# First transfers on one queue in order of need, and the mask product of the key sums on ScalarE: a graph attention layer on 8 cores

## The chip, the cores and the metric

The kernel runs on 8 cores of one Trainium2 chip (two dies, cores 0 to 3 and 4 to 7). No core talks to another: each computes two of the sixteen batches. The metric is the device time in microseconds of the slowest core. The engines of a core are TensorE (PE; its weight loads are a track of their own, PEld), VectorE (DVE), ScalarE (ACT), GpSimd (POOL) and SyncE (SP, which here only issues transfers).

## What is computed

```python
# x: (16, 512, 384), adj: (16, 512, 512), weights 384 x 384, 12 heads of 32
q = (x @ Wq.T).reshape(B, N, 12, 32)
k = (x @ Wk.T).reshape(B, N, 12, 32)
v = (x @ Wv.T + bv).reshape(B, N, 12, 32)
a = einsum('bnhd,bmhd->bhnm', q, k) * 384 ** -0.5 + adj[:, None]
pad_mask = all(a == 0, axis=-1)              # such rows give zeros
a = nan_to_num(softmax(where(pad_mask[..., None], -inf, a)))
o = einsum('bhnm,bmhd->bnhd', a, v).reshape(B, N, 384)
y = layernorm(x + o @ Wo.T + bo)
```

All of it is float32.

## The kernel before

**Numbers in two parts.** A float32 operand of a projection is kept as a rounded part (`_hi`) and the rest (`_lo`), and each product is three matmuls. ACT makes the high parts with a copy (`x_high_part`, L688; `w_high_part`, L684), DVE the low parts (`x_low_part`, L794; `w_low_part`, L789) of the x tiles and of the first three weight pieces, POOL those of weight pieces 3 to 5 (L371), by subtraction. Of x, transposed, there are three tiles of 128x512 (256 KB each). The weight pieces are, in the order of `W_PIECES`: 0 `wk_a` and 1 `wq_a` (the first 128 columns of Wk and Wq, 192 KB each), 2 `wk_b` and 3 `wq_b` (the rest, 384 KB each), 4 `wv_a` and 5 `wo_a` (576 KB each).

**The first transfers.** SP issues them on its queue one after the other: x tile 0, pieces 0, 1 and 2, adjacency tile 0, pieces 3 and 4, adjacency tile 1, the bias row, adjacency tiles 2 and 3. ACT issues x tiles 1 and 2 on its own queue (L741) before it does anything else.

**The head.** PE runs nine warm-up matmuls on a tile of zeros (L625). Then `first_pair` (L507) projects the first 128 columns of K and Q together, six matmuls for each of the three x tiles, eighteen in all, in two banks: it needs piece 0 for the first matmul and piece 1 for the second. Then come the second K chunk (L478, nine matmuls), `linear_sums` (L518, four tiny matmuls), the scores of units 0 to 2 (L555), the second Q chunk (nine matmuls), and the loop. ACT works in this order: x tile 0, pieces 0 and 1, x tiles 1 and 2, piece 2, high part of K chunk 0 (L706), piece 3, high part of Q chunk 0 (L709), piece 4, high part of K chunk 1, the first exponential. DVE: the low parts, K chunk 0, Q chunk 0, K chunk 1, the copy of the linear sums (L814), the first row maximum (L783), Q chunk 1.

**Key sums.** To find rows that are all zero, the kernel needs sums of the scores over the keys. The copy of L706 also sums each row of a K chunk into a column of `k_sum`. That column times `head_mask` (128x4: which rows belong to which of four heads) is `k_sum_heads`, the right operand of `linear_sums`. DVE makes that product in L803, right behind the low part of the K chunk (L800), after a wait for `lin_done`, so that the matmuls of the chunk before have read the buffer. There are six K chunks, so L803 runs six times.

**The loop.** Ninety-six units (2 batches x 3 groups x 2 halves x 4 heads x 2 row tiles), one per step s. At step s, PE makes the scores of unit s+3 (L561), transposes the weights of unit s in four matmuls (L572), and adds a piece of other work from the list `CHUNKS`: projections of the next groups, transposed reciprocals (L543), the output projection. The product with V goes in at fixed steps (L592). DVE takes row maxima with the adjacency added (`row_max`, L783), ACT exponentials (L692); both copy transposed weights from PSUM (L925 by DVE for the units in `VECTOR_UNITS`, L737 by ACT for the others). POOL makes further low parts, the spread of reciprocals, and adds the output bias to the residual (`add_bias`, L387, 128x1536). Each engine executes its own list in order. SP moves the parts of K and Q to `kq_stack` (L309) before each group.

Of the kernel before, what the change touches and what calls it, by code (L numbers as in the profile page):

```python
# [19 lines left out]
ALU = mybir.AluOpType  # L20
ACT = mybir.ActivationFunctionType
# [7 lines left out]
P = 128  # L29
# [5 lines left out]
G = D // P  # L35
A = P // HD
# [104 lines left out]
def wait(engine, semaphore, count):  # L141

    if count > 0:
        engine.wait_ge(semaphore, count)


def build(nc, x_t, x, adj, wk_a, wq_a, wk_b, wq_b, wv_a, wo_a, bv, bo, out):
    with ExitStack() as ctx:
# [10 lines left out]
        head_mask = sb("head_mask", [P, A])  # L159
# [3 lines left out]
        x_cols = sb("x_cols", [P, G, N])  # L163
# [11 lines left out]
        k_sum = sb("k_sum", [P, G])  # L175
        k_sum_heads = sb("k_sum_heads", [P, A], F32R)
# [38 lines left out]
        x_loaded = [sem(f"x_loaded{t}") for t in range(G)]  # L215
# [3 lines left out]
        warm_ready, cleared, ident_ready, mask_ready = sem("warm_ready"), sem("cleared"), sem("ident_ready"), sem("mask_ready")  # L219
        w_hi_ready, w_lo_by_vector, w_lo_by_pool = sem("w_hi_ready"), sem("w_lo_by_vector"), sem("w_lo_by_pool")  # L220
        x_hi_ready, x_hi_by_pool, x_lo_by_vector, x_lo_by_pool = sem("x_hi_ready"), sem("x_hi_by_pool"), sem("x_lo_by_vector"), sem("x_lo_by_pool")
        kq_done, kq_hi_ready, kq_lo_ready = sem("kq_done"), sem("kq_hi_ready"), sem("kq_lo_ready")
# [44 lines left out]
        @block.sync  # L267
        def _(sp):
            def load_w(i):
                src = (wk_a, wq_a, wk_b, wq_b, wv_a, wo_a)[i]  # L270
                sp.dma_start(w_raw(i), src).then_inc(w_loaded[i], 16)

            def load_x(b, t):
                if b:

                    sp.wait_ge(x_lo_by_vector, t + 1)
                sp.dma_start(x_cols[:, t, :], x_t[b, t * P:(t + 1) * P, :]).then_inc(x_loaded[t], 16)

            def load_adj(b, t):
                sp.dma_start(adj_rows[:, t, :], adj[b, t * P:(t + 1) * P, :]).then_inc(adj_loaded[t], 16)  # L280

            def load_adj_half(b, half):

                sp.wait_ge(max_done, UNITS * b - UNITS_H * (HALVES - 1 - half))
                for n2 in range(PER_HALF):
                    load_adj(b, half * PER_HALF + n2)

            def load_bias(rows, src, loaded):
                sp.dma_start(rows[:, :], src.rearrange("(o d) -> o d", o=1).broadcast_to([P, D])).then_inc(loaded, 16)

            def load_resid(b):
                if b == 0:

                    sp.wait_ge(w_lo_by_pool, len(W_PIECES) - W_BY_VECTOR)
                sp.dma_start(resid[:, b], x[b].rearrange("(t p) d -> p t d", p=P)).then_inc(resid_loaded, 16)

            def stack(b, g, between=None):


                n = G * b + g  # L300
                wait(sp, scores_done, UNITS_G * (n + 1 - STACK_SLOTS))

                sp.wait_ge(kq_lo_ready, 2 * n + 2)

                order = (2, 3, 0, 1) if (b, g) == (0, 0) else range(A)
                for a in order:
                    own = slice(HD * a, HD * a + HD)
                    for j, parts in enumerate(STACK_PARTS):
                        sp.dma_start(kq_stack[HD * j:HD * j + HD, n % STACK_SLOTS, a].bitcast(F32),  # L309
                                     kq_parts[own, n % KQ_SLOTS, parts].bitcast(F32)).then_inc(stack_loaded[g][a], 16)  # L310
                    if between and a == order[1]:
                        between()

            def store(b, t):
                sp.wait_ge(y_ready, NT * b + t + 1)
                sp.dma_start(out[b, t * P:(t + 1) * P, :], resid[:, b, t, :]).then_inc(stored, 16)

            load_x(0, 0)
            load_w(0)
            load_w(1)  # L320
            load_w(2)
            load_adj(0, 0)
            load_w(3)
            load_w(4)
            load_adj(0, 1)
            load_bias(bv_rows, bv, bv_loaded)
            for t in range(PER_HALF, NT):
                load_adj(0, t)

            def load_rest():  # L330
                load_w(5)
                load_bias(bo_rows, bo, bo_loaded)
                for t in range(G):
                    load_x(1, t)

            stack(0, 0)
            load_rest()
            stack(0, 1)
            load_resid(0)
            stack(0, 2)  # L340
            stack(1, 0, lambda: load_adj_half(1, 0))
            load_resid(1)
            load_adj_half(1, 1)
            stack(1, 1)
            stack(1, 2)
            for b in range(B):
                for t in range(NT):
                    store(b, t)

            sp.wait_ge(stored, 16 * NT * B)  # L350
# [329 lines left out]
        def _(act):  # L680
            def w_high_part(i):
                w, cols = W_PIECES[i]
                act.wait_ge(w_loaded[i], 16)
                nc.scalar.activation(w_hi[:, w, :, cols], w_raw(i), ACT.Copy).then_inc(w_hi_ready, 1)  # L684
# [10 lines left out]
            def chunk(kind, index, b, bank):  # L695
                n = G * b + index
                if kind == "k":
                    act.wait_ge(kq_done, 2 * n + 1)
                    if n >= KQ_SLOTS:

                        before, g = divmod(n - KQ_SLOTS, G)
                        for a in range(A):
                            act.wait_ge(stack_loaded[g][a], 16 * BLOCKS * (before + 1))
                        act.wait_ge(scores_done, DIRECT)
                        act.wait_ge(lin_done, n + 1 - KQ_SLOTS)
                    nc.scalar.activation(kt_hi[:, n % KQ_SLOTS, :], bank[:, :], ACT.Copy, accum_out=k_sum[:, index:index + 1]).then_inc(kq_hi_ready, 1)  # L706
                if kind == "q":
                    act.wait_ge(kq_done, 2 * n + 2)
                    nc.scalar.activation(qt_hi[:, n % KQ_SLOTS, :], bank[:, :], ACT.Copy, scale=SCALE).then_inc(kq_hi_ready, 1)  # L709
                if kind == "r":  # L710
                    take_recip(G * b + index, bank)
# [25 lines left out]
                nc.scalar.activation(pt[:, h % PT_SLOTS, a, :, n2 * P:(n2 + 1) * P],  # L737
                                     turn_bank[u % TURN_BANKS][:, :].rearrange("p (m n) -> p m n", m=NT), ACT.Copy).then_inc(pt_by_scalar, 1)

            for t in (1, 2):  # L740
                act.dma_start(x_cols[:, t, :], x_t[0, t * P:(t + 1) * P, :]).then_inc(x_loaded[t], 16)  # L741
            x_high_part(0)
            w_high_part(0)
            w_high_part(1)
            x_high_part(1)
            x_high_part(2)
            w_high_part(2)
            chunk("k", 0, 0, first_bank[0])
            w_high_part(3)
            chunk("q", 0, 0, first_bank[1])  # L750
# [25 lines left out]
        def _(dve):  # L776
# [19 lines left out]
            def chunk(kind, index, b, bank):  # L796
                if kind == "k":
                    dve.wait_ge(kq_hi_ready, 2 * (G * b + index) + 1)
                    slot = (G * b + index) % KQ_SLOTS
                    nc.vector.tensor_tensor(kt_lo[:, slot, :], bank[:, :], kt_hi[:, slot, :].bitcast(F32), ALU.subtract).then_inc(kq_lo_ready, 1)  # L800

                    wait(dve, lin_done, G * b + index)
                    nc.vector.tensor_tensor(k_sum_heads[:, :], head_mask[:, :], k_sum[:, index:index + 1].broadcast_to([P, A]),  # L803
                                            ALU.mult).then_inc(k_sum_ready, 1)
                if kind == "q":
                    dve.wait_ge(kq_hi_ready, 2 * (G * b + index) + 2)
                    slot = (G * b + index) % KQ_SLOTS
                    nc.vector.scalar_tensor_tensor(qt_lo[:, slot, :], bank[:, :], SCALE, qt_hi[:, slot, :].bitcast(F32),  # L808
                                                   ALU.mult, ALU.subtract).then_inc(kq_lo_ready, 1)
                if kind == "lin":  # L810
                    dve.wait_ge(lin_done, G * b + index + 1)
                    first = b * UNITS + index * UNITS_G
                    of_heads = bank[:, 0:UNITS_G].rearrange("p (h n a) -> p h a n", h=HALVES, n=PER_HALF)
                    nc.vector.tensor_copy(heads(lin[:, first:first + UNITS_G]), of_heads).then_inc(lin_read, 1)  # L814
                if kind == "v":
                    dve.wait_ge(bv_loaded, 16)
                    dve.wait_ge(v_done, NT * b + index + 1)
                    nc.vector.tensor_tensor(v_rows[:, index, :], bank[:, 0:D], bv_rows[:, :], ALU.add).then_inc(v_ready, 1)
                if kind == "o":
                    statistics(b, (index,), {index: bank})  # L820
# [111 lines left out]
            x_low_part(1)  # L932
            x_low_part(2)
            w_low_part(2)
            dve.wait_ge(mask_ready, A)
            for (kind, index), bank in zip(FIRST_CHUNKS[:4], first_bank):
                chunk(kind, index, 0, bank)
            row_max(0)
# [71 lines left out]
```

## Time and profile before

| | |
|---|---|
| median of 3 runs | 170.56 us (170.49 to 170.64) |
| the profiled execution | 170.76 us |
| span of its slowest core, core 0 | 169.0 us |
| spans of its eight cores | 166.2 to 169.0 us |
| PE, PEld busy | 156.5 us (93%), 116.0 us (69%) |
| DVE, ACT, POOL busy | 132.9 us (79%), 117.6 us (70%), 51.3 us (30%) |
| PE share of the chain that ended last | 85% |

The span counts from the first to the last instruction of a core; the profiled execution took 1.76 us more than the span of its slowest core. Lines "L12" are lines of the kernel. In a timeline, a row is the start in us, the duration, the engine, the line and the operation, out <- in, the count, and in brackets the idle time of the engine before it and what ended it. Instructions of an engine can overlap in the rows, so that the distance of two starts is what one costs in a row of several.

### The profile page before, as it was taken

How to read it: one execution, taken by the hardware profiler on the slowest of the kernel's cores; microseconds unless marked ns; L12 is line 12 of the kernel's file. 1: busy time of each engine (PE TensorE's matmuls, PEld its weight loads, DVE VectorE, ACT ScalarE, POOL GpSimd, SP SyncE). 2: the span in 40 equal slices, each digit the busy share in tenths (PEclk: the TensorE clock that was granted, in tenths of full speed). 3: DMA queues.
4: the chain of work that ended last, by engine and by line, in shares of the span. 5: the costliest groups of instructions: out<-in, count | busy, mean ns of one | idle time of the engine just before them, and what ended most of it. 6: DMA issues, size and time to landing. Idle time of an engine off the chain costs nothing.

```text
span 169.0 us, 3431 instructions; the slowest of 8 cores (166.2 to 169.0 us)
## 1 busy us (share of the span) xinstructions
PE 156.5 (93%) x1021; PEld 116.0 (69%) x1021; DVE 132.9 (79%) x336; ACT 117.6 (70%) x283; POOL 51.3 (30%) x91
## 2 busy tenths in 40 slices
PE   7289999999899997999999999999999999999960
PEld 2067779998656785755887759985579954967760
DVE  0260669989683999957889789989799997999792
ACT  3252539998996987866989487985859975996200
POOL 2000810000799593100412000870000585551112
PEclk9957999999999999999999999999999999999999
DMA  5896298999089400539808920000870012010022
GB/s 131 242 308 220 62 199 138 189 279 239 20 258 210 95 4 0 118 79 238 254 0 241 211 54 0 0 6 0 197 175 4 0 47 93 8 45 1 4 93 93
DMA packets 10386, 19.23 MB, mean 114 GB/s; under 512 B 1664, under 2 KB 4224, under 8 KB 10368
## 3 DMA queue, kind: packets, MB, share of 16 engines
q1 hardware_dynamic: 10080, 18.49, 43.4%
q10 hardware_dynamic: 288, 0.52, 1.2%
q8 instruction: 9, 0.15, 0.4%
q14 instruction: 9, 0.07, 0.1%
HBM read 8.00 MB, written 1.57 MB: 57 GB/s over the span
## 4 chain that ended last, share of the span: by engine, by line
PE 85%; DVE 4%; DMA 4%; ACT 2%; issue 1%; SPq 0%; POOLq 0%; POOL 0%; DVEq 0%; ACTq 0%
PE turn_bank L572 26%; PE chunk_bank L478 21%; PE o_bank L592 14%; PE score_bank L561 12%; DMA pt<-wq_a 4%; PE score_bank L478 3%; PE turn_bank L507 2%; PE chunk_bank L507 2%; PE chunk_bank L543 2%; PE score_bank L555 2%; DVE p_rows L783 1%; PE o_bank L478 1%; PE chunk_bank L518 1%; DVE k_sum_heads L803 1%; DVE kq_parts L808 1%
## 5 line engine op out<-in xcount | busy, mean ns | idle before, releaser
L692 ACT ACTIVATE p_rows<-p_rows,neg_max 128x512 f32<-128x512 f32 x96 | 68.6, 716 | 12.3 <-DVE neg_max L783 11.9
L783 DVE CUSTOM_DVE_ANT_0 p_rows<-score_bank,adj_rows 128x512 f32<-128x512 f32 x96 | 63.4, 681 | 0.0
L572 PEld LDWEIGHTS turn_bank<-ident,p_rows 128*128 128x128 f32 x384 | 45.9, 141 | 23.0 <-issue 8.3
L572 PE MATMUL turn_bank<-ident,p_rows 128*128 128x128 f32 x384 | 58.9, 275 | 1.1 <-ACT p_rows L692 1.1
L737 ACT ACTIVATE pt<-turn_bank 128x512 f32<-128x512 f32 x50 | 29.6, 593 | 16.9 <-PE turn_bank L572 16.5
L561 PE MATMUL score_bank<-kq_stack 96*128 96x512 f32 x92 | 40.3, 438 | 0.5 <-DVE neg_max L783 0.5
L925 DVE COPY pt<-turn_bank 128x512 f32<-128x512 f32 x46 | 31.7, 689 | 9.3 <-PE turn_bank L572 8.7
L592 PE MATMUL o_bank<-pt,v_rows 128*32 128x512 f32 (+1 forms) x224 | 24.6, 540 | 0.0
L561 PEld LDWEIGHTS score_bank<-kq_stack 96*128 96x128 f32 x92 | 17.4, 189 | 1.8 <-DVE neg_max L783 0.9
L692 ACT ACTIVATION_READ_ACCUMULATOR p_rows<-p_rows,neg_max 128x1 f32 x96 | 18.2, 190 | 0.0
L421 POOL TENSOR_TENSOR ot_lo<-o_cols,ot_hi 128x512 fp32r<-128x512 f32 x3 | 3.9, 1289 | 30.9 <-ACT ot_hi L728 30.9
L478 PE MATMUL chunk_bank<-xt_hi,w_hi 128*128 128x512 f32 x27 | 12.4, 459 | 0.3 <-DVE kq_parts L808 0.3
L421 POOL TENSOR_TENSOR xt_lo<-o_cols,xt_hi 128x512 fp32r<-128x512 f32 (+1 forms) x3 | 3.3, 1105 | 26.3 <-ACT xt_hi L728 26.3
L592 PEld LDWEIGHTS o_bank<-pt,v_rows 128*32 128x32 f32 x224 | 5.3, 108 | 8.6 <-issue 8.1
L478 PE MATMUL chunk_bank<-w_hi,xt_hi 128*128 128x384 f32 x27 | 10.7, 396 | 0.0
L478 PE MATMUL chunk_bank<-xt_hi,w_lo 128*128 128x512 f32 x27 | 10.7, 395 | 0.0
L478 PE MATMUL chunk_bank<-xt_lo,w_hi 128*128 128x512 f32 x27 | 10.6, 393 | 0.0
L800 DVE TENSOR_TENSOR kq_parts<-chunk_bank,kq_parts 128x512 fp32r<-128x512 f32 x6 | 4.1, 690 | 6.7 <-ACT kq_parts L706 6.5
L371 POOL TENSOR_TENSOR w_lo<-pt,w_hi 128x768 fp32r<-128x768 f32 (+1 forms) x2 | 4.5, 2246 | 15.3 <-ACT w_hi L684 15.3
L478 PE MATMUL chunk_bank<-w_lo,xt_hi 128*128 128x384 f32 x27 | 9.1, 337 | 0.0
L478 PE MATMUL chunk_bank<-w_hi,xt_lo 128*128 128x384 f32 x27 | 9.1, 337 | 0.0
L371 POOL TENSOR_TENSOR w_lo<-resid,w_hi 128x1152 fp32r<-128x1152 f32 x1 | 2.7, 2655 | 21.2 <-ACT w_hi L684 21.2
(111 smaller groups left out, 222.1 us busy)
## 6 DMA issues: line engine op xcount, KB each, us to landing
kq_stack<-kq_parts SPq DMA_DIRECT2D x72, 128.0 KB, 2.5
adj_rows<-adj SPq DMA_DIRECT2D x8, 256.0 KB, 5.9
resid<-x SPq DMA_DIRECT2D x2, 768.0 KB, 5.2
out<-resid SPq DMA_DIRECT2D x8, 192.0 KB, 1.9
x_cols<-x_t SPq DMA_DIRECT2D x4, 256.0 KB, 8.4
pt<-wv_a SPq DMA_DIRECT2D x1, 576.0 KB, 10.6
resid<-wo_a SPq DMA_DIRECT2D x1, 576.0 KB, 6.6
x_cols<-x_t ACTq DMA_DIRECT2D x2, 256.0 KB, 5.8
```

The source lines that it names most:

```text
L371: nc.gpsimd.tensor_tensor(w_lo[:, w, :, cols], w_raw(i), w_hi[:, w, :, cols].bitcast(F32), ALU.subtract).then_inc(w_lo_by_pool, 1)
L421: nc.gpsimd.tensor_tensor(lo[:, g, cols], o_cols[:, cols], hi[:, g, cols].bitcast(F32), ALU.subtract).then_inc(o_lo_ready, 1)
L478: last = pe.matmul(dst, left[i][:, t, left_cols], right[j][:, t, right_cols], start=(t == 0 and i == j), stop=(t == G - 1 and i == 1))
L507: last = pe.matmul(bank[:, :], weight(w)[part][:, t, 0:P], x_part[:, t, :], start=(t == 0 and part == 0 and x_part is xt_hi), stop=(t == G ...
L561: pe.matmul(bank[:, :], q_stack[:, slot, a, rows], k_stack[:, slot, a, :], start=True, stop=True).then_inc(scores_done, 1)
L572: last = pe.transpose(turn_bank[u % TURN_BANKS][:, m * P:(m + 1) * P], p_rows[:, u % SLOTS, m * P:(m + 1) * P], ident[:, :])
L592: last = pe.matmul(o_bank[a * HD:(a + 1) * HD, sum_cols(i)], v_rows[:, m, head:head + HD], keys, start=(m == 0), stop=(m == NT - 1), tile_ ...
L692: nc.scalar.activation(p_rows[:, u % SLOTS, :], p_rows[:, u % SLOTS, :], ACT.Exp, bias=neg_max[:, u:u + 1], scale=-1.0, accum_out=row_sum[ ...
L737: nc.scalar.activation(pt[:, h % PT_SLOTS, a, :, n2 * P:(n2 + 1) * P], turn_bank[u % TURN_BANKS][:, :].rearrange("p (m n) -> p m n", m=NT) ...
L783: nc.vector.tensor_tensor_reduce(p_rows[:, u % SLOTS, :], score_bank[u % SCORE_BANKS][:, :], adj_rows[:, t, :], -1.0, BIG, ALU.add, ALU.mi ...
L800: nc.vector.tensor_tensor(kt_lo[:, slot, :], bank[:, :], kt_hi[:, slot, :].bitcast(F32), ALU.subtract).then_inc(kq_lo_ready, 1)
L925: nc.vector.tensor_copy(pt[:, h % PT_SLOTS, a, :, n2 * P:(n2 + 1) * P], turn_bank[u % TURN_BANKS][:, :].rearrange("p (m n) -> p m n", m=NT ...
```

## The change

SP issues x tiles 1 and 2 itself, behind pieces 0 and 1 and ahead of piece 2; ACT issues nothing. Piece 3 goes ahead of adjacency tile 0. The mask product leaves DVE: ACT makes it with a copy of `head_mask` whose scale is the column of `k_sum`, right behind L706, after a wait for L706 itself (its sum must be there) and the wait for `lin_done`. The wait for the mask goes from DVE to ACT.

```diff
             load_x(0, 0)
             load_w(0)
             load_w(1)
+            load_x(0, 1)
+            load_x(0, 2)
             load_w(2)
+            load_w(3)
             load_adj(0, 0)
-            load_w(3)
             load_w(4)
             load_adj(0, 1)
             load_bias(bv_rows, bv, bv_loaded)
@@ ScalarE, chunk(), kind "k", behind L706
+                    act.wait_ge(kq_hi_ready, 2 * n + 1)
+                    wait(act, lin_done, n)
+                    nc.scalar.activation(k_sum_heads[:, :], head_mask[:, :], ACT.Copy, scale=k_sum[:, index:index + 1]).then_inc(k_sum_ready, 1)
@@ ScalarE, start of its program
-            for t in (1, 2):
-                act.dma_start(x_cols[:, t, :], x_t[0, t * P:(t + 1) * P, :]).then_inc(x_loaded[t], 16)
             x_high_part(0)
             w_high_part(0)
             w_high_part(1)
             x_high_part(1)
             x_high_part(2)
             w_high_part(2)
+            act.wait_ge(mask_ready, A)
             chunk("k", 0, 0, first_bank[0])
@@ VectorE, chunk(), kind "k", behind L800
-                    wait(dve, lin_done, G * b + index)
-                    nc.vector.tensor_tensor(k_sum_heads[:, :], head_mask[:, :], k_sum[:, index:index + 1].broadcast_to([P, A]),
-                                            ALU.mult).then_inc(k_sum_ready, 1)
@@ VectorE, before its first chunks
-            dve.wait_ge(mask_ready, A)
```

## Rows read from the trace of the kernel before

**Rows 1.** The page: its head.
```profile
span 169.0 us, 3431 instructions; the slowest of 8 cores (166.2 to 169.0 us)
```

**Rows 2.** Spans and granted clock of two of the eight cores.
```profile
core 2: 166.2 us, clock 0.994
...
core 5: 168.7 us, clock 0.996
```

**Rows 3.** Timeline of core 0, the head up to the first K chunk's copy.
```profile
8.68 0.52 ACT L684 ACTIVATE w_hi<-pt 128x384 fp32r<-128x384 f32 x1 [0.76 <-DMA pt<-wq_a]
...
9.26 0.79 PE L507 MATMUL turn_bank<-xt_hi,w_hi 128*128 128x512 f32 x1 [0.54 <-ACT w_hi L684]
...
15.89 0.60 ACT L706 ACTIVATE kq_parts<-chunk_bank 128x512 fp32r<-128x512 f32 x1 [4.91 <-PE chunk_bank L507]
```

**Rows 4.** Timeline of core 2, the same two steps.
```profile
7.93 0.79 PE L507 MATMUL turn_bank<-xt_hi,w_hi 128*128 128x512 f32 x1 [0.30 <-ACT w_hi L684]
...
13.16 0.60 ACT L706 ACTIVATE kq_parts<-chunk_bank 128x512 fp32r<-128x512 f32 x1 [3.28 <-PE chunk_bank L507]
```

**Rows 5.** Timeline of core 5, the same two steps.
```profile
10.11 0.80 PE L507 MATMUL turn_bank<-xt_hi,w_hi 128*128 128x512 f32 x1
...
15.78 0.60 ACT L706 ACTIVATE kq_parts<-chunk_bank 128x512 fp32r<-128x512 f32 x1 [3.95 <-PE chunk_bank L507]
```

**Rows 6.** Windows of core 0: stretch, busy time of the engines, clock, DMA share, GB/s.
```profile
5.00:9.00 4.00, 0.70 (x2) 0.19 (x1) 1.25 (x2) 1.47 (x3) 0.00 (x0) 0.90 0.95 279
9.00:14.00 5.00, 4.74 (x11) 3.78 (x12) 2.73 (x4) 1.98 (x4) 0.00 (x0) 0.50 1.00 306
```

**Rows 7.** DMA issues of core 0: size, median us from issue to landing.
```profile
pt<-wv_a SPq DMA_DIRECT2D x1, 576.0 KB, 10.6
x_cols<-x_t ACTq DMA_DIRECT2D x2, 256.0 KB, 5.8
pt<-wk_b SPq DMA_DIRECT2D x1, 384.0 KB, 7.9
```

**Rows 8.** Timeline of core 0: the transfer queue of SP, piece 2.
```profile
2.11 0.43 SPq L271 DMA_DIRECT2D pt<-wk_b  x1
```

**Rows 9.** Timeline of core 0 behind the first K chunk's copy.
```profile
16.38 0.19 ACT L706 ACTIVATION_READ_ACCUMULATOR kq_parts<-chunk_bank 128x1 f32 x1
...
16.48 0.84 ACT L684 ACTIVATE w_hi<-pt 128x768 fp32r<-128x768 f32 x1
...
18.57 1.65 PE L555 MATMUL score_bank<-kq_parts 32*128 32x512 f32 x9
```

**Rows 10.** Timeline of core 0 around the second mask product.
```profile
17.47 4.46 POOL L371 TENSOR_TENSOR w_lo<-pt,w_hi 128x768 fp32r<-128x768 f32 x2 [15.34 <-ACT w_hi L684]
...
20.07 1.89 DVE L803 TENSOR_TENSOR k_sum_heads<-head_mask,k_sum 128x4 fp32r<-128x4 f32 x1
...
22.75 0.93 PE L555 MATMUL score_bank<-kq_parts 32*128 32x512 f32 x3 [0.25 <-issue]
```

**Rows 11.** Timeline of core 0: the third mask product, and PE shortly behind it.
```profile
42.60 0.15 DVE L803 TENSOR_TENSOR k_sum_heads<-head_mask,k_sum 128x4 fp32r<-128x4 f32 x1
...
44.25 0.66 PE L572 MATMUL turn_bank<-ident,p_rows 128*128 128x128 f32 x4 [0.73 <-ACT p_rows L692]
```

**Rows 12.** Timeline of core 0 around the fourth mask product.
```profile
60.04 3.48 POOL L387 TENSOR_TENSOR resid<-resid,bo_rows 128x1536 f32<-128x1536 f32 x1
...
61.66 1.90 DVE L803 TENSOR_TENSOR k_sum_heads<-head_mask,k_sum 128x4 fp32r<-128x4 f32 x1
...
63.31 0.40 PE L478 MATMUL chunk_bank<-xt_hi,w_lo 128*128 128x512 f32 x1
...
64.22 0.51 PE L561 MATMUL score_bank<-kq_stack 96*128 96x512 f32 x1 [0.51 <-DVE neg_max L783]
...
65.06 0.66 PE L572 MATMUL turn_bank<-ident,p_rows 128*128 128x128 f32 x4 [0.34 <-ACT p_rows L692]
...
68.09 0.50 PE L478 MATMUL chunk_bank<-xt_hi,w_hi 128*128 128x512 f32 x1 [0.32 <-DVE kq_parts L808]
```

## The prediction

> **What bounds the kernel now.** I read the page's head, then the spans of the cores, then the timeline of the head core by core, and last the places in the loop where PE is idle. In the page the reader is to see that the slowest core's span is 169.0 us and the fastest one's 166.2 [rows 1, 2], although all eight run the same program: something that differs between cores costs up to 2.8 us. The timelines say where. The copy of the first K chunk, which ends the first eighteen matmuls, starts at 15.89 us on core 0, at 13.16 on core 2, at 15.78 on core 5 [rows 3 to 5]. Taken off the spans, these leave 153.1, 153.0 and 152.9 us. Behind that copy every core thus takes the same time, and the whole difference is made ahead of it. What is earlier there is earlier at the end, as long as nothing else becomes late.
>
> Ahead of it there are two parts. The first Q matmul starts when piece 1 has landed and been copied: on core 0 ACT was idle until the transfer, copied at 8.68 and PE started at 9.26 [rows 3]; on core 2 it started at 7.93, on core 5 at 10.11 [rows 4, 5]. From there to the copy it takes 6.63, 5.23 and 5.67 us. This second part is PE's clock: in the stretch from 9 to 14 us core 0 was granted 0.50, the level of 1.2 GHz, with PE busy nearly all the time, after a stretch from 5 to 9 us in which PE was busy for only 0.70 us and the clock stood at 0.90 on average [rows 6]. How long a core stays at the low rate differs, and I have no row that ties it to the length of the idle time before; I take these durations as a spread, 5.2 to 6.6 us, that the change leaves as it is.
>
> **Transfers.** The change takes x tiles 1 and 2 (2 x 256 KB = 524 thousand bytes) from ACT's queue, where they run beside the first pieces, and puts them behind piece 1. They were issued at the very start and landed 5.8 us later in the median [rows 7], so wholly ahead of piece 1, which landed just before 8.68 [rows 3]. The transfer engines were busy (0.95) and moved 279 GB/s meanwhile [rows 6]. Bytes no longer ahead of piece 1: 524 thousand by 279 GB/s = 1.9 us. That one queue alone can keep up is seen from 9 to 14 us, when ACT's queue had long been empty: 306 GB/s [rows 6]. The low end: the late cores are late by stragglers, not by bytes, and keep some of that, 1.0 us. The high end: the share scales. Piece 1 is at 1180 thousand bytes now and at 655 thousand then; with 8.68 us less some 1.8 us before much arrives (an estimate: by 9 us core 0 had moved 279 GB/s x 4 us = 1.1 MB since 5 us, which leaves little for the first two), 6.9 us x 0.44 = 3.1 us. I take 1.9, the end that rests on a rate of its own.
>
> By the Trainium skill ("DMA: Bandwidth & Descriptors", section "Queues, rings and completion order"), each transfer engine serves the queue rows it has work for in turn, packet by packet. By that rule a second queue takes its half from the first as long as it lasts, and the sum would be the same 1.9 us; the landing time of the x tiles agrees. The same page ("Issuing engines are not separate DMA queues") says that a second issuing engine saves only issue time, which speaks against the move to SP: what that time is here comes next.
>
> What SP now issues later: one issue takes it about 0.43 us [rows 8], two more put piece 2 at 3.0 instead of 2.11 us. It lands 7.9 us after issue now, at 10.0 [rows 7, 8], because as many bytes are ahead of it; these are the same bytes in both kernels, so I expect it at 10.0 still, and nothing for the 0.9 us. With copy and subtraction it is ready near 12. PE wants it when the eighteen matmuls are done, at 7.4 + 5.2 or later, 12.6: covered, by 0.6 us. The x tiles are wanted at about 10 and, at the low rate, 12.5 us; the last lands where piece 1 landed, at 8.7, and is ready 1.4 us on: covered. Piece 3 goes ahead of adjacency tile 0 and comes earlier. Piece 4 has the same bytes ahead of it and lands 10.6 us after its issue [rows 7], at some 14.5 us; ACT comes to it now after piece 3's copy, at 16.48 + 0.84 = 17.3 us at the earliest [rows 9], and then at 15.4. Also covered, but on a core where it lands two us later it would hold up the second K chunk's copy, which has 1.9 us of cover once L803 is gone from DVE (below). A head much faster than forecast would run into it.
>
> **The mask product on ACT.** Six are added to ACT. Nothing there shows one of 128x4. Its nearest row is the read of the accumulator, 0.19 us [rows 9]; before it stands the wait for L706, which ACT did not have: from 16.48, where the next copy now starts, to the end of the read at 16.57 [rows 9] plus about 0.1 for the signal. So 0.1 + 0.2 = 0.3 us each; from 0.1 (started in the pipeline, as short rows overlap the next one) to 0.6 (both in full, with the drain of ACT). I take 0.3. Queued behind it are, in the head, the copy of piece 3 and that of Q chunk 0, for which the scores at 18.57 wait: +0.3 there. What PE does next takes most of it back, see below. In the loop there are four. At 42.60 the chunk's product is followed by a PE stall of 0.73 us on an exponential at 44.25 [rows 11]; ACT's list there is full (the copy of piece 5 stands in it too), so 0.3 us more goes on the path. At the place of 61.66 [rows 12] ACT's exponentials follow one another closely behind the chunk's copy: 0.3 more. Of the last two, ACT has idle time behind them: nothing, and 0.3 each if that cover is gone.
>
> **The mask product off DVE.** Six of 0.15 us [rows 11] would be hidden, as PE never waits there. But two of the six take 1.9 us: at 20.07 until 21.96, with POOL's subtractions ending at 17.47 + 4.46 = 21.93 [rows 10], and at 61.66 until 63.56, with POOL's addition ending at 60.04 + 3.48 = 63.52 [rows 12]. DVE stood until POOL was done, and the first row maximum behind it with it. That goes. What is late next:
> - In the head, PE's scores of unit 3 start at 22.75, only 0.25 us after the Q chunk ended at 22.50 [rows 10]. Everything ahead is 0.3 later by ACT, so they start at 22.8: net +0.05. The 1.74 us that DVE saves there are worth 0.25.
> - In the loop, PE is idle for 0.51 us at 64.22 on the row maximum, for 0.34 at 65.06 on the exponential behind it, and for 0.32 at 68.09 on DVE's low part of Q [rows 12]: 1.17 us, and DVE's whole delay of 1.75 bounds it. Idle time is counted from modelled ends, and matmuls overlap in the rows: the one at 63.31 is shown with 0.40 us [rows 12], of which part would lie beside its successor. So I take 1.4, about midway. Less ACT's 0.3: -1.1 us.
>
> By the Trainium skill ("SBUF — State Buffer", section on the ports) a VectorE instruction with two SBUF inputs waits for a GpSimd instruction that reads SBUF, and one with at most one such input does not. By it the row maximum, whose other input is in PSUM, isn't held when it takes L803's place beside POOL's work. If it were, the gains of this part would be nil, which is among the rivals.
>
> **The sum**, against the profiled execution's 170.76 us: transfers -1.9, head +0.05, the place at 44 us +0.3, the place at 62 us -1.1: -2.65, that is 168.1 us. The median of the runs shown is 0.2 us below the profiled execution, so I forecast 167.9 us.
>
> **Rivals.**
> (a) Only the loop and not the transfers: the late cores stay late, because their slow start comes from the memory and not from the queue, and the largest of eight draws of 5.2 to 6.6 us falls on one of them. For it: core 5 waits 2.2 us longer than core 2 for the same bytes [rows 4, 5]. Against: the engines were busy throughout [rows 6]. It gives a third of 1.9, so -1.4 in all: 169.2 us.
> (b) More from the transfers than the bytes: the gain scales, 3.1 us, or PE, idle for less time ahead of the first pair, is granted the high clock sooner. The three cores' 5.23 to 6.63 leave 1.4 us for that. -3.9: 166.7 us. From there on piece 4 and piece 2 hold the head.
> (c) ACT becomes the bound: the product costs 0.6, or the row maximum is held by POOL as L803 was. Then the loop gives +0.6 at 44 us, +0.6 - 0.2 at 62 us, head +0.35 and nothing is won by DVE; with the transfers' 1.9 that is -0.5: 170.1 us.
> (d) Slower: x tiles 1 and 2 now land behind the two pieces, and a straggler holds them. If x tile 2 lands over 3 us later than piece 1 (now 5.8 us after its issue, ahead of it), PE waits in its first pairs, falls to 1.2 GHz again and loses what it won; it decides from x tile 2 ready later than 12.5 us on the slowest core. With 1 us of waiting and 1.4 us more of the low clock (the spread of the durations), nothing won by the transfers, and 0.75 us from the mask product's parts: +1.65, so 172.2 us.
> (e) That the change doesn't do what it says: ACT's copy could wait for POOL too, as DVE's did. I found no ACT instruction that is longer beside POOL's work, and the copy has one SBUF tensor to read and a column for its scale, so I leave it within (c).
>
> **How the numbers follow.** Chances: forecast 0.50, (a) 0.19, (b) 0.14, (c) 0.09, (d) 0.08. The range: the forecast alone has 1.0 to 3.1 us for the transfers and 0.1 to 0.6 for each product, 166.7 to 168.9; (a) and (b) lie beside it and are taken in, most of (c) and all of (d) are not: 166.2 to 169.6. A measurement of this kernel can tell about 0.2% (0.34 us) from no change: faster than 170.2 counts as faster. That is the forecast, (a), (b) and half of (c): 0.87. Same, half of (c) and some of (d): 0.06. Slower: 0.07.
>
> **What would show it.** Transfers: the first Q matmul of core 0 at 7.4 us instead of 9.26, and every core's copy of the first K chunk some 1.9 us earlier, with span minus that start at 152.2 instead of 153.0. The product: a row of ACT of about 0.2 us behind each read of the accumulator, and piece 3's copy 0.3 us further from it. DVE: no row of 1.9 us; the first row maximum 1.7 us nearer to the head's first scores than now; no PE stall at what is now 64.22, one of about 1.0 us at what is now 44.25. The forecast is wrong if the first Q matmul starts less than 1 us earlier on the slowest core, if an L507 matmul waits for x_hi or x_lo, or if a row maximum of 2 us stands where L803 stood.

## The result, and the profile after

| | before | after |
|---|---|---|
| ratio of the times | 1 | 0.9883 (95% interval 0.9856 to 0.9911) |
| time | 170.55 us (170.32 to 170.75, 6 runs) | 168.37 to 168.63 us (3 of 6 runs) |
| profiled execution | 170.76 us | 168.37 us |
| spans of the cores | 166.2 to 169.0 us | 162.5 to 166.5 us |

In the other three of the six runs, which took 187 to 191 us, two to four cores had a mean granted clock of 0.80 to 0.87, and these runs are left out of what follows; the profiled execution stays in, though cores 4 to 7 are 1.3% longer in the median than cores 0 to 3, at a lower clock, because cores with its lowest clock of 0.975 stand in the two runs of 168.6 us too. The kernel is 2.0 us faster; 2.65 were forecast, 167.9 us.

The page of the kernel after, slowest core (core 6), where the lines behind the changes have other numbers, by one to five:
```profile
span 166.5 us, 3436 instructions; the slowest of 8 cores (162.5 to 166.5 us)
...
PE 156.5 (94%) x1021; PEld 116.1 (70%) x1021; DVE 129.3 (78%) x330; ACT 119.7 (72%) x289; POOL 51.3 (31%) x91
```
DVE has lost 3.6 us; the two stalled products alone took 3.8 [rows 10, 12]. ACT has gained 2.1. The same two steps as in [rows 3 to 5], first on core 0, then on core 6, in the timelines of the kernel after:
```profile
6.48 0.50 PE L509 MATMUL turn_bank<-xt_hi,w_hi 128*128 128x512 f32 x1 [0.85 <-ACT w_hi L686]
...
10.65 0.60 ACT L708 ACTIVATE kq_parts<-chunk_bank 128x512 fp32r<-128x512 f32 x1 [0.85 <-PE chunk_bank L509]
```
```profile
7.48 0.50 PE L509 MATMUL turn_bank<-xt_hi,w_hi 128*128 128x512 f32 x1 [1.69 <-ACT w_hi L686]
...
13.16 0.60 ACT L708 ACTIVATE kq_parts<-chunk_bank 128x512 fp32r<-128x512 f32 x1 [2.36 <-PE chunk_bank L509]
...
13.88 0.30 ACT L711 ACTIVATE k_sum_heads<-head_mask,k_sum 128x4 fp32r<-128x4 f32 x1
...
14.08 0.83 ACT L686 ACTIVATE w_hi<-pt 128x768 fp32r<-128x768 f32 x1
...
15.54 0.58 PE L520 MATMUL turn_bank<-k_sum_heads,kq_parts 128*128 128x4 f32 x4 [0.22 <-ACT kq_parts L714]
...
16.17 1.65 PE L557 MATMUL score_bank<-kq_parts 32*128 32x512 f32 x9
...
17.74 0.68 DVE L787 CUSTOM_DVE_ANT_0 p_rows<-score_bank,adj_rows 128x512 f32<-128x512 f32 x1
...
18.85 0.63 PE L480 MATMUL o_bank<-xt_hi,w_hi 128*128 128x512 f32 x1
19.28 0.63 PE L480 MATMUL o_bank<-xt_lo,w_hi 128*128 128x512 f32 x1
...
21.55 0.96 PE L557 MATMUL score_bank<-kq_parts 32*128 32x512 f32 x3
```
The latest first Q matmul is at 7.48 us where it was at 10.11 [rows 5], and the latest copy of the first K chunk at 13.16 where it was at 15.89 [rows 3]: 2.7 us earlier. But a part that had been the same on all cores no longer is. Span minus that copy is 151.85 us on core 0 and 153.3 on core 6; before, it was 152.9 to 153.1 on all eight. The split is ahead of the scores of unit 3 (21.55 on core 6, 17.51 on core 0): from the copy to them it takes 8.39 us on core 6, and 6.86 on core 0, as before (22.75 less 15.89, [rows 3, 10]). The difference lies in the nine matmuls of the second Q chunk, most of them 0.43 us apart on core 6 (19.28 less 18.85) and 0.23 on core 0. The windows of core 6, kernel after (columns as in [rows 6]), show the clock:
```profile
14.00:18.00 4.00, 3.73 (x20) 2.64 (x19) 2.21 (x5) 3.32 (x7) 2.93 (x2) 1.00 0.59 176
18.00:21.50 3.50, 3.50 (x9) 2.29 (x8) 0.43 (x2) 0.82 (x2) 1.51 (x1) 0.52 0.90 200
```
From 18 us on, a second stretch at the level of 1.2 GHz (0.52), which no core of the kernel before had at this place. Ahead of it PE had done small work: four matmuls of four columns, nine on 32 rows, and 0.22 us of waiting for ACT. Cores 4, 5 and 6 show it, and 4 and 6 have the longest spans.

From the scores of unit 3 to the end it takes 144.95 us on core 6 (166.5 less 21.55) instead of 146.25 on core 0 before (169.0 less 22.75): the loop gained 1.3, and compared core by core 0.9 to 1.3. PE's longest wait in it, core 6 after:
```profile
43.32 0.65 PE L574 MATMUL turn_bank<-ident,p_rows 128*128 128x128 f32 x4 [1.06 <-ACT p_rows L694]
```
The waits at 64.22, 65.06 and 68.09 [rows 12] are gone; the one at 44.25 is 1.06 us instead of 0.73 [rows 11].

The head has new waits too, on cores that are ahead of the slowest. On cores 1, 2 and 3 PE waits 0.22 to 0.52 us for an x tile, and on cores 1, 2, 3 and 7 it waits 0.20 to 1.08 us for the low part of piece 2. Core 1:
```profile
9.05 0.80 PE L509 MATMUL chunk_bank<-xt_hi,w_hi 128*128 128x512 f32 x1 [0.22 <-ACT xt_hi L690]
```

### The profile page after: what moved, and what is told of

The parts are those of the page before. It is cut to its first block, busy times and chain, and to the rows that moved or that the text cites. A ratio compares the mean times of both kernels' runs of the same rounds, so it can differ in the third digit from the quotient of the medians.

```text
span 166.5 us, 3436 instructions; the slowest of 8 cores (162.5 to 166.5 us)
## 1 busy us (share of the span) xinstructions
PE 156.5 (94%) x1021; PEld 116.1 (70%) x1021; DVE 129.3 (78%) x330; ACT 119.7 (72%) x289; POOL 51.3 (31%) x91
## 3 DMA queue, kind: packets, MB, share of 16 engines
HBM read 8.00 MB, written 1.57 MB: 57 GB/s over the span
## 4 chain that ended last, share of the span: by engine, by line
PE 86%; ACT 4%; DMA 3%; DVE 2%; issue 2%; SPq 0%; POOLq 0%; POOL 0%; ACTq 0%; DVEq 0%
PE turn_bank L574 26%; PE chunk_bank L480 21%; PE o_bank L594 14%; PE score_bank L563 12%; DMA pt<-wq_a 3%; PE score_bank L480 3%; PE o_bank L480 2%; PE turn_bank L509 2%; PE chunk_bank L545 2%; PE chunk_bank L509 2%; PE score_bank L557 2%; PE chunk_bank L520 1%; ACT w_hi L686 1%; ACT p_rows L694 1%; DVE kq_parts L809 1%
## 5 line engine op out<-in xcount | busy, mean ns | idle before, releaser
L787 DVE DVE_READ_ACCUMULATOR2_ANT neg_max<- 128x1 f32 x96 | 8.0, 83 | 0.0
```

Of the source, the lines that this page charges most:

```text
L787: nc.vector.tensor_tensor_reduce(p_rows[:, u % SLOTS, :], score_bank[u % SCORE_BANKS][:, :], adj_rows[:, t, :], -1.0, BIG, ALU.add, ALU.mi ...
```

## The experiments

Three theories went in. **A**: the head gains 2.5 us, the product on ACT gains a good 1 us in the loop, and a second stretch of low clock on some cores takes 1.5 back. **B**: the transfers are the whole gain and the product is worth nothing. **C**: loop and head vary, and the clock is no cause. "The changed kernel" is the kernel after.

**The changed kernel again**, no edit.

> The changed kernel again, beside the others. My theory: the transfers move the head's first chunk 2.5 us forward, the mask product wins about 1.2 us in the loop, and on some cores a second stretch of TensorE's lower rate, in the second Q chunk behind the first scores (0.43 us from matmul to matmul where others show 0.23), gives back 1.6 us; the slowest core has it. Then 168.6 us again, and the cores fall in two groups: span minus the start of the first K chunk's copy near 151.9 us without that stretch, near 153.3 us with it. The rival, that the loop itself varies, expects the two groups not to follow the clock.

Ratio 0.9848 (0.9821 to 0.9876), 168.4 to 169.1 us. On cores 3 and 4, which have the second stretch, it takes 153.4 us from the first K copy to the end, on the others but one 151.8 to 152.8. That one, core 7, ends last (166.5) for another reason, a wait in the loop for the transfers of K and Q parts:
```profile
PE score_bank L563 <- DMA kq_stack<-kq_parts: 1.9, 1, 1.9
```
So the two groups of theory A are there and follow the clock, but the slowest core is in neither: core 7 has no second stretch, and its loop is 2.5 us longer, as theory C had it. Both things are at work.

**Transfers alone.** The product back to DVE, in the old form and place (only the two operations are shown, not the waits that move with them):
```diff
+                    nc.vector.tensor_tensor(k_sum_heads[:, :], head_mask[:, :], k_sum[:, index:index + 1].broadcast_to([P, A]), ALU.mult)
-                    nc.scalar.activation(k_sum_heads[:, :], head_mask[:, :], ACT.Copy, scale=k_sum[:, index:index + 1])
```

> The transfers alone; the mask product stays with DVE. My theory: the first K chunk's copy 2.5 us earlier on the slowest core, then span minus that start as before, 153.0 us, plus 1.6 us where the second Q chunk runs at the lower rate: 168.0 to 169.5 us. If the stretch of lower rate comes from the earlier head, it is here too; if it comes from the product on ACT (PE idle 0.2 us ahead of the linear sums), it is absent here. Rival: the transfers give all of the gain and the product nothing: 168.6 us, the same as the changed kernel.

Ratio 0.9873 (0.9836 to 0.9911). No core has the second stretch. But cores 0, 1, 4 and 7, whose first K copy was early, gained less than they were early: on core 1 it starts at 11.58, and the span is 166.7. Its timeline:
```profile
15.97 1.17 ACT L686 ACTIVATE w_hi<-pt 128x1152 fp32r<-128x1152 f32 x1 [2.48 <-DMA pt<-wv_a]
...
17.21 2.65 POOL L373 TENSOR_TENSOR w_lo<-pt,w_hi 128x1152 fp32r<-128x1152 f32 x1 [2.21 <-ACT w_hi L686]
...
18.35 1.53 DVE L803 TENSOR_TENSOR k_sum_heads<-head_mask,k_sum 128x4 fp32r<-128x4 f32 x1
...
19.89 0.67 DVE L783 CUSTOM_DVE_ANT_0 p_rows<-score_bank,adj_rows 128x512 f32<-128x512 f32 x1
```
Piece 4 lands when it lands; ACT, then POOL wait for it, DVE's product stands until POOL is done at 19.86, and the first row maximum stands behind it. With this product on DVE an early head is partly lost.

The slowest core here, core 3 (167.5 us), is a different case. PE waited for an x tile, and most of its first eighteen matmuls, from 8.13 us on and thus already ahead of the wait, were 0.43 us apart:
```profile
9.61 0.79 PE L509 MATMUL chunk_bank<-xt_hi,w_hi 128*128 128x512 f32 x1 [0.43 <-ACT xt_hi L690]
```
Its K copy starts at 14.64, 7.70 us after its first Q matmul, more than on any core before. So an x tile can now come too late.

Theory B is not refuted by the times: 0.9873 and 0.9848 have overlapping intervals, so on top of the transfers the product, in its first place, can't be told from nothing. Its gain in the loop is seen only in the rows.

**The product alone.** The changed kernel with the old transfers; SP's list, put back as it was, is not shown:
```diff
+            for t in (1, 2):
+                act.dma_start(x_cols[:, t, :], x_t[0, t * P:(t + 1) * P, :]).then_inc(x_loaded[t], 16)
```

> The product on ACT alone; the transfers as before. My theory: the head as before, 0.3 us later behind the first K chunk's copy; span minus that start 151.9 us instead of 153.0, so 169.4 us. Rival 1: the product costs ACT what it saves DVE: 170.5 us. Rival 2: the second stretch of lower rate belongs to it: cores with 153.3 us behind the copy, 170.9 us.

Ratio 1.0025 (0.9997 to 1.0053): not told from no change. Yet the loop behind unit 3's scores takes 144.9 to 145.0 us on five cores, 1.1 less than before. On cores 0, 3 and 4 the second Q chunk ran at up to 0.43 us a matmul, and 0 and 4 end last:
```profile
core 0: 169.2 us, clock 0.966
...
core 4: 169.5 us, clock 0.966
```
My theory's 169.4 missed, rival 2 named the cause. The stretch is here without the earlier head and was absent with the earlier head alone: it belongs to the product in this place.

**The product on DVE with one tensor input.**
```diff
+                    nc.vector.tensor_scalar(k_sum_heads[:, :], head_mask[:, :], k_sum[:, index:index + 1], None, ALU.mult)
```

> Transfers as changed; the product on DVE, but as one operation of a tensor with a column as its scalar, so with one tensor read from SBUF instead of two. If the two stalls of 1.9 us come from the second tensor input beside POOL's reads, this row takes 0.15 us everywhere, ACT is spared 0.3 us each, and the loop is 0.3 to 0.6 us shorter than in the changed kernel: 168.1 us. Rival: any DVE instruction that reads and writes only SBUF in this form waits for POOL, the 1.9 us rows stay, and the time is that of the transfers alone.

Ratio 0.9930 (0.9913 to 0.9947). The rival is right about the row: it waits for POOL too. Core 7:
```profile
17.26 2.64 POOL L373 TENSOR_TENSOR w_lo<-pt,w_hi 128x1152 fp32r<-128x1152 f32 x1 [1.94 <-ACT w_hi L686]
...
18.40 1.53 DVE L803 TENSOR_SCALAR k_sum_heads<-head_mask,k_sum 128x4 fp32r<-128x4 f32 x1
```
18.40 + 1.53 = 19.93, POOL's end is 19.90; without POOL the form takes 0.22 us. So it isn't the second tensor alone that holds a DVE instruction. The rival's time missed: it expected that of the transfers alone (0.9873), and this is about 1 us more. In the profile the slowest core is core 7 (168.3 us), where ACT got piece 4 only at 16.02 and PE then stood idle for 2.02 us ahead of the scores of unit 3; why the form should cost more on the whole stays open.

**PE's idle time filled.** Two matmuls on zeros, behind the second K chunk and ahead of the first linear sums:
```diff
+            for i in range(2):
+                pe.matmul(o_bank[:, :], warm[:, 0:P], warm[:, :], start=True, stop=True)
```

> The changed kernel with two matmuls on zeros (128x512, bf16, into the bank of the second Q chunk, which starts it anew) ahead of the first linear sums, where PE stands idle for 0.2 us since ACT makes the product ahead of the Q copy. In the runs so far only kernels with the product there show cores whose second Q chunk runs at 0.43 us a matmul. If that stretch of the lower rate comes from PE's little work between the second K chunk and the second Q chunk, the filling keeps the rate up: no core with more than 0.25 us a matmul there, at a price of 0.2 to 0.4 us for all cores, so 168.0 us. Rival: it has to do with the time of the program and not with PE's work: two or three cores still show it, and the time is 168.9 us.

Ratio 0.9816 (0.9783 to 0.9848), 167.4 us; by the ratios 0.5 to 1.1 us less than the changed kernel in its two comparisons. No core has the second stretch, and nothing is paid: on core 2, with its K copy at 14.09, the first scores start at 17.10, 3.01 us later, the same distance as on core 6 of the changed kernel. The windows of that core:
```profile
14.00:18.00 4.00, 3.94 (x21) 2.96 (x22) 1.40 (x3) 3.84 (x9) 2.00 (x2) 1.00 0.39 142
18.00:21.00 3.00, 3.00 (x17) 1.98 (x13) 1.37 (x4) 1.10 (x3) 2.46 (x1) 1.00 0.78 171
```
PE's busy time goes from 3.73 to 3.94 us of four, and the clock stays at 1.00; taken from 14.93 on, as far behind the K copy as on core 6, it is 3.94 as well.

By itself this is one profile of eight cores. The count over all profiles says more. In the five with the product in its first place and nothing to fill the gap, 21 cores show PE waiting 0.19 to 0.22 us ahead of the linear sums, and 11 of these have the second stretch; the other 19 cores, 16 of which were held up by piece 2 just before, show no such wait, and none of them has the stretch. So the wait goes with the stretch but doesn't settle it: core 6 of the changed kernel's second profile waited 0.21 us, was busy for 3.73 of four too, and kept its clock at 1.00. What decides between such cores stays open.

**The product deferred** behind the Q copies, and by three steps in the loop:
```diff
             chunk("q", 0, 0, first_bank[1])
+            key_sum(0, 0)
...
+                for steps, kind, index, b, own in done_chunks(s - 3):
+                    if kind == "k":
+                        key_sum(b, index)
```

> The changed kernel with each product taken later in ACT's list: behind the copy of Q chunk 0, behind that of Q chunk 1, and three steps after the K chunk in the loop. My theory: the 0.3 us in front of the Q copy go, PE has no idle time ahead of the linear sums, the second stretch of the lower rate goes as in the kernel before, and PE's wait for the exponential at what was 44.25 us shrinks from 1.1 back to 0.7 us: 168.1 us, span minus the scores of unit 3 at 144.6 us. Rival: ACT isn't what PE waits for there and the order of the product is worth nothing: 168.6 us.

Ratio 0.9791 (0.9764 to 0.9818), 167.0 us, 1.1 less than expected. No core has the second stretch, from unit 3's scores to the end it takes 144.6 us on most cores, and PE's wait, core 2, is the old one:
```profile
PE turn_bank L574 <- ACT p_rows L694: 0.7, 1, 0.7
```

**Piece 4 ahead of adjacency tile 0**, on top of that:
```diff
             load_w(3)
+            load_w(4)
             load_adj(0, 0)
-            load_w(4)
```

> The kernel with deferred products, and weight piece 4 ahead of adjacency tile 0. On cores whose first K chunk is early ACT now stands idle up to 2.5 us for piece 4, and the second K chunk's copy and POOL's low part of piece 4 stand behind it. My theory: it lands 0.8 us earlier (256 KB at 300 GB/s), the fast cores gain up to 0.8 us, the slowest ones, late in the first chunk, nothing: within 0.3 us of the deferred kernel. Rival: the new order makes the first row maximum wait for adjacency tile 0: up to 1 us slower.

Ratio 0.9792 (0.9752 to 0.9832): the same, as expected. From the first K copy to the end it takes 150.9 to 151.1 us on seven cores, where the deferred kernel had up to 153.4 on its early ones. But only one core was really early here (core 6, K copy at 11.72), so that this shows little of what piece 4's place is worth. One of the two slowest, core 5 (165.0 us), waited 1.57 us for an x tile and 1.6 us in the loop for parts of K and Q.

**Fifteen warm-up matmuls** in the changed kernel:
```diff
-WARM_MATMULS = 9
+WARM_MATMULS = 15
```

> The changed kernel with fifteen warm-up matmuls instead of nine, so that PE is busy until about 6.5 us instead of 5.2, and idle for less than 1 us before the first Q matmul. If the idle time before it is what takes the rate down, the eighteen first matmuls take 4.2 us on all cores instead of 4.2 to 6.3: first K copy of the slowest core at 12.0 us instead of 13.0 and 167.6 us. Rival: the durations are the same spread as before, and the time is 168.7 us or, where the warm-up ends behind the weights, some tenths more.

Ratio 0.9805 (0.9764 to 0.9847), 166.9 to 167.5 us. From the first Q matmul to the K copy it takes 4.0 to 4.7 us on the eight cores, where the changed kernel has 4.2 to 6.3. Waits left aside, at most two of the eighteen matmuls of a core start over 0.35 us behind the one before; in the profile of the kernel after it is seven to ten on cores 1, 4, 5 and 6. Core 2, last of all, began latest and still was early:
```profile
7.99 0.50 PE L509 MATMUL turn_bank<-xt_hi,w_hi 128*128 128x512 f32 x1 [0.40 <-ACT w_hi L686]
...
12.15 0.60 ACT L708 ACTIVATE kq_parts<-chunk_bank 128x512 fp32r<-128x512 f32 x1 [1.64 <-PE chunk_bank L509]
```
It is last (165.7 us), and it alone has the second stretch: 153.5 us from the copy to the end, against 151.9 to 152.6 on the others.

**The combination**: deferred, piece 4 forward, fifteen warm-ups.

> The version to which the runs so far point: deferred products, piece 4 ahead of adjacency tile 0, fifteen warm-up matmuls. If what each was worth adds up (fifteen warm-ups keep the first eighteen matmuls at 4.0 to 4.7 us, the deferral takes the second stretch of the lower rate and 0.5 us of the loop), the first K copy of the slowest core starts at 12.2 us, span minus that 151.5 us, and the time is 165.7 us. Rival: an early head now runs into pieces 2 to 4, which land when they land, and the time stays at 166.9 us as with nine.

Ratio 0.9717 (0.9665 to 0.9769), 165.9 to 167.9 us in five runs: the best here, 1.3 to 1.7% below the changed kernel. First K copies at 11.25 to 12.24 us. PE is at the high rate in the first eighteen matmuls of every core; on cores 5 and 6 they still take 5.9 and 5.4 us, because PE waits 1.69 and 0.92 us for an x tile. Three runs are at 165.9 to 166.2, near the 165.7 expected; in the profiled one (167.93) core 3 ends last (166.1), having waited in the loop for parts of K and Q:
```profile
PE score_bank L563 <- DMA kq_stack<-kq_parts: 2.2, 1, 2.2
```
This wait and the x tiles are what the profile shows as next. Nothing was tried against either.

**The product alone, deferred.**

> The transfers as before, the product on ACT but deferred. My theory: what the product on ACT in front of the Q copy won in the loop was taken back by the second stretch of the lower rate on some cores; without it, span minus the scores of unit 3 is 144.6 us instead of 146.1 and the rest as before: 1.7 us less than the kernel before, 169.0 us. Rival: with the transfers as before the product is worth nothing wherever it stands: 170.7 us.

Ratio 0.9882 (0.9832 to 0.9932), 169.1 to 169.5 us. From the first K copy to the end it takes 150.9 to 151.0 us on all eight cores, 2.1 less than before. Against 1.0025 for the same product in its first place: where it stands decides whether it is worth 2 us or nothing.

**Piece 3 back behind adjacency tile 0** in the changed kernel:
```diff
             load_w(2)
-            load_w(3)
             load_adj(0, 0)
+            load_w(3)
             load_w(4)
```

> The changed kernel, but weight piece 3 behind adjacency tile 0 again, as before the change. My theory: of the transfers' gain all comes from the x tiles; piece 3 lands 0.8 us later and ACT waits for it only on cores whose first K chunk is early, so the slowest core and the time stay: 168.7 us, within 0.3. Rival: piece 3's place carries part of the gain, the Q copy of all cores comes later: 169.5 us.

Ratio 0.9861 (0.9809 to 0.9913), against 0.9848: no difference that can be told, within some 0.9 us. So most of the transfers' gain comes from the x tiles. The starts agree: in the ten profiles with the x tiles behind pieces 0 and 1 the first Q matmul of a core starts at 5.3 to 8.4 us, in the three with the old order at 7.9 to 10.4.

## Why the prediction was right, and where its steps were not

The time lay in the range and on the side that was forecast. The likeliest case was 0.7 us too good. That it came so close is in part luck: the gains of the head and of the loop were forecast 0.8 and 0.5 us too small, and the 1.5 us that the clock takes back were left out.

- **What bounds the kernel**: held. The spans differ by the head; with the product alone, deferred, it is 150.9 to 151.0 us from the K copy to the end on all eight cores, so that part is again the same for all.
- **Transfers, -1.9 us**: mis-sized. The latest first Q matmul came 2.6 us earlier, the latest K copy 2.7. The true size lies between the two ends I had, bytes by rate (1.9) and share (3.1). On core 0 the Q matmul moved from 9.26 to 6.48, 2.8 us; I had written 7.4.
- **x tiles and piece 2 "covered"**: wrong on half of the cores. PE waited 0.22 to 0.52 us for an x tile on cores 1 to 3, a sign that I had named for the forecast being wrong, and up to 1.08 us for piece 2's low part. None of these cores was the slowest of the changed kernel; with the transfers alone, the slowest core was one that waited for an x tile.
- **"Durations of 5.2 to 6.6 us that the change leaves as it is"**: wrong. They became 4.2 to 6.3, and fifteen warm-ups made them 4.0 to 4.7: what PE does ahead of the first Q matmul does count. I had it in rival (b) and gave it 0.14. The length of the idle time alone doesn't order the cores: core 1 waited 0.34 us for its first Q matmul and took 6.25, core 2 of the second profile waited 1.88 and took 4.24.
- **0.3 us for a product on ACT**: held; its row is 0.30 us, and the next copy starts 0.92 us after L708 (14.08 less 13.16) instead of 0.59 (16.48 less 15.89, [rows 3, 9]).
- **Head +0.05**: held on cores with neither the second stretch nor a wait for a piece (6.86 us from copy to scores of unit 3 in both kernels), wrong by 1.5 us on those with the stretch. This was the missed step. I had asked what is late next behind a wait of ACT, but not what PE's 0.2 us of idle time can do to its clock.
- **The place at 44 us, +0.3**: held, 0.33 (0.73 to 1.06).
- **The place at 62 us, -1.1**: mis-sized. The loop as a whole gained 1.1 on most cores; with the 0.33 lost at 44 us, all else must have given about -1.5 (an estimate by difference), near this place's bound of 1.75 less 0.3. The deferred kernel, whose wait there is 0.7 again, gained 1.5.
- **Rivals**: (c) didn't come. The row maximum was not held by POOL: at 17.74 on core 6 it takes 0.68 us, with a subtraction of POOL running until 19.51. (d) didn't come in the changed kernel's time, but what it describes stands in the profile of the transfers alone, on its slowest core.

The balance: head -2.7, second stretch +1.5, loop -1.3 make -2.5, the difference of the spans (169.0 to 166.5).

By the Trainium skill ("SBUF — State Buffer", section "Who interferes with whom") a tensor_scalar can, if its operands allow, enter a mode that takes the port pair shared with GpSimd too, and whoever issued first then blocks the other. The trace agrees so far that the scalar form took 1.53 us beside POOL and 0.22 without it; in which mode it ran, no row shows. I had used that page's line on two inputs and left out that its line on one input holds only outside such modes.

## What to carry to other kernels

Order first transfers by need on one queue: here two tiles on a second queue, needed later, had held back the pieces needed first by some 2 us. Look then at whether the tiles moved back have become late themselves. When an operation is moved to another engine, put it behind what that engine's waiters wait for; here a later place made the difference between nothing and 2 us. And where PE goes from full matmuls to small ones, look at the granted clock of the stretch behind: here a wait of 0.2 us went with its loss on 11 of 21 cores, and filling the wait with matmuls on zeros was free.

## What was not expected of the hardware

The low clock came back in the middle of the head, after a stretch in which PE was shown busy for 3.73 of 4 us, on 11 of 40 cores in the five profiles (four kernels, the changed one twice) that have the product in front of the Q copy with nothing to fill PE's wait, and on none of the 64 cores of the other eight. And a DVE product of 128x4 took 0.15 us by itself (0.22 in the form with one tensor) and up to 1.9 beside POOL, until POOL's instruction ended, in either form that was tried.
